# Turned rows of the first normalisation in the ring, of the third in Y; last mixture in twos with four buffers; start reordered

## The chip, the cores and the metric

The kernel runs on the 8 cores of one Trainium2 chip, as one launch. The metric is the device time of the slowest core in microseconds. The kernel before takes 578.14 us (median of 3 runs, 578.1 to 578.39).

## The reference, cut to what matters

Two transformer blocks with adaptive layer normalisation run on x of 16 batches, 512 rows and 128 columns, in float32. `c` gives per batch a shift, a scale and a gate for each half of a block.

```python
h = layernorm(x) * (1 + ca) + sa
x = x + ga * attention0(h)        # 8 heads of 64, softmax over 512 keys
h = layernorm(x) * (1 + cb) + sb
x = x + gb * experts0(h)          # best of 8 experts, 100 rows each, counted over all batches in order
h = layernorm(x) * (1 + ca1) + sa1
x = x + ga1 * attention1(h)       # 16 heads of 8, bias added behind the softmax, layernorm behind
h = layernorm(x) * (1 + cb1) + sb1
x = x + gb1 * mixture1(h)         # all 8 experts of 128 -> 512 -> 128 with SiLU, weighted by two softmaxes
```

Each core returns 2 of the 16 batches. The capacity of 100 rows per expert is counted over the batches ahead of it, so a core also runs the first block's attention on earlier batches until all experts are full.

## The kernel before, in words

**Batches.** A core walks a path of batches, k = 0 to 3 in the short path that ran here: two earlier batches only for their counts (k = 0, 1), then its own two (k = 2, 3). `path_steps` (L44) writes the order of all work out by hand, as one list of steps; every engine walks that one list and does its part of each step, so the list sets the order on each engine. Each engine waits on semaphores for what it reads and for what it overwrites.

**First attention.** A batch has 4 pairs of heads, p = 0 to 3. `ht` n turns the rows of normalisation n on TensorE into PSUM, from which ScalarE makes the rounded part hT (L898) and the full value (L899) and VectorE the rest (L1144). `ht` 0 is the first normalisation of a batch (ahead of attention 0), `ht` 1 the second (ahead of the experts), `ht` 2 the third (ahead of attention 1) and `ht` 3 the fourth (ahead of the mixture). `proj0` makes queries and keys of a pair, `max0` four times the products whose row maxima VectorE takes (L1155), `mt0` turns the maxima (L1561) so that ScalarE can copy them as a row (L926), `sc0` four times the scores with that row subtracted, of which ScalarE takes the exponential (L936), `pv0` the products with V in bank O, `z0` the sums. In `pair` (L62) the maxima of the next pair are spread between the scores of this one; in pair 2 of batch k stands `ht` 0 of batch k + 1, between `pv0` and the last `sc0`, and right behind come `mt0` of pair 3, `proj0` of the next batch, and `sc0` of pair 3.

**Second attention** has 4 groups of 4 heads for each of two batches, with `max1` (L1282), `mt1` (L1693) and `sc1` (L999). `ht` 2 of batch 2 stands in the last batch's pair 2 behind its third score block, that of batch 3 in group 2 of batch 2 (`before1`, L131).

**PSUM.** Seven of eight banks serve here as a ring of three units of two banks (`ring`, L454; NU = 3) and a single bank Y (L456); the eighth, O, takes the value products. `on_side` (L264) says which steps use Y: those in SIDE, `ht` 0 and `ht` 1, and `mt1` and `d1` of the first own batch. All other units take the ring in turn. A step that claims a unit (`claim`, L1474) waits on TensorE until the user of it three ring units earlier, or the last user of Y, has been read (`freed_by`, L587): a `max0` by VectorE, an `sc0` by ScalarE's exponential, an `ht` by ScalarE's second reading L899.

**Mixture.** For each batch 32 rounds: `gu` n makes gate and up products (6 matmuls, 512 columns); ScalarE copies one half to a buffer hs (L1034; NH = 3 buffers, taken in turn) and takes the tanh of the other (L1037), VectorE forms the gate's part (L1358), GpSimd multiplies (L859), and `down` n multiplies by the down weights (8 records of 128 columns). `gu` n stands two rounds ahead of `down` n. With every even `gu`, ScalarE (L1047) and VectorE (L1352) split the weights of the next two. The first own batch's mixture lies between steps of the last batch's second attention; the last batch's mixture runs alone to the end, in the order gu, down, gu, down, but for its last four: gu 30, gu 31, down 28, down 29, down 30, down 31. VectorE adds an expert's result every fourth round (L1417) and at down 25 folds in gate and residual (L1378, L1380).

**Start.** L143 lists the steps ahead of the first pair. `init` 6 multiplies the other modulation products into O (12 records) and ScalarE copies them (L886, L887); it stands between the first and second `max0`.

Of the kernel before, what the change touches and what calls it, by code (L numbers as in the profile page):

```python
# [33 lines left out]
E1, FF = 8, 512  # L34
FC = FF // P
TEMP = 0.1
NH = 3
NU = 3
NF = E1 * FC
WARM, WARM_VE, WARM_RSTD, WARM_HT = 16, 6, 4, 4  # L40
# [3 lines left out]
def path_steps(total):  # L44
# [3 lines left out]
    first, last = total - OWN, total - 1  # L48
    steps, mixture = [], []

    def add(k, *s):
        steps.append((k, s))

    def ahead(k, p):

        if p + 1 < PAIRS:
            return [(k, ("max0", p + 1, i)) for i in range(4)], (k, ("mt0", p + 1))
        if k < last:
            return [(k + 1, ("max0", 0, i)) for i in range(4)], (k + 1, ("mt0", 0))
        return [(first, ("max1", 0, i)) for i in range(8)], (first, ("mt1", 0))  # L60
# [58 lines left out]
    def project(k, p):  # L119

        k, p = k + (p + 2) // PAIRS, (p + 2) % PAIRS
        add(*((k, "proj0", p) if k <= last else (first, "proj1", p)))

    def after0(k, at):

        between = {(1, 0): [("out0",), ("ln", 1)], (1, 1): [("lnb", 1)], (1, 2): [("ht", 1)], (1, 3): [("gate0",)],
                   (2, 0): [("pos",)]}
        for s in between.get(at, ()):
            add(k, *s)

    def before1(k, at):  # L131

        for s in {(2, 0): [("ln", 2)], (2, 1): [("lnb", 2)], (2, 2): [("ht", 2)]}.get(at, ()):
            add(k, *s)
# [6 lines left out]
                steps.append(mixture.pop(0))  # L141

    for s in (("load",), ("init", 0), ("ln", 0), ("init", 1), ("lnb", 0), ("init", 5), ("ht", 0), ("scb",),  # L143
              ("init", 7), ("proj0", 0), ("v0", 0), ("max0", 0, 0), ("init", 6), ("max0", 0, 1), ("v0", 1),
              ("max0", 0, 2), ("max0", 0, 3), ("proj0", 1), ("init", 2)):
        add(0, *s)
    add(0, "mt0", 0)
    for k in range(total):
        for p in range(PAIRS):
            if k < last:  # L150
                pair(k, p)
                continue
            maxima, turned = ahead(k, p)
            prev = (k, p - 1) if p else (k - 1, PAIRS - 1)
            for jc in range(NC):
                add(k, "sc0", p, jc)
                if jc:
                    add(k, "sum0", p, jc)
                else:
                    if p == 0:  # L160
                        add(prev[0], "pv0", prev[1], NC - 2)
                    add(prev[0], "pv0", prev[1], NC - 1)
                if p == jc == 0:
                    add(k, "v0", 0)
                    add(k, "v0", 1)
                if jc:
                    add(k, "pv0", p, jc - 1)
                if jc == 1:
                    add(prev[0], "z0", prev[1])
                if jc in (1, 2):  # L170
                    n = len(maxima) // 2
                    steps.extend(maxima[n * (jc - 1):n * jc])
                if jc == 3:
                    steps.append(turned)
                    add(prev[0], "zt", prev[1])
                    add(prev[0], "rzb", prev[1])
                    project(k, p)
                after0(k - 1, (p, jc))
                before1(first, (p, jc))
            add(prev[0], "rz0", prev[1])  # L180
    groups = [(k, g) for k in range(first, total) for g in range(G)]
    for n, (k, g) in enumerate(groups):
        prev, nxt = groups[n - 1] if n else None, groups[n + 1] if n + 1 < len(groups) else None
        for jc in range(NC):
            for hp in range(2):
# [13 lines left out]
                if hp == 1:  # L199
                    if n == 0 and jc == 1:  # L200
                        for s in ("z0", "zt", "rzb"):
                            add(last, s, PAIRS - 1)
                    if n == 0 and jc == 2:
                        add(last, "rz0", PAIRS - 1)
                    if n == 0 and jc == 3:
                        after0(last, (1, 0))
                    if n == 1:
                        after0(last, (1, jc + 1) if jc < 3 else (2, 0))
                    if n == 2:
                        before1(last, (2, jc))  # L210
                    if prev and jc == 1:
                        add(prev[0], "nat", prev[1])
                    if n == G:
                        for s in ((), ("post1",), ("norm1",), ("gain1",))[jc:jc + 1]:
                            if s:
                                add(first, *s)
                            if jc == NC - 1:
                                add(first, "ln", 4)
                    if n == G + 1 and jc < 2:
                        add(first, "weights", 2 * jc)  # L220
                    if n == G + 1 and jc < 3:
                        add(first, *(("lnb", 4), ("ht", 3), ("route",))[jc])
                        if jc == 2:
                            mixture = mixture_steps(first)
# [6 lines left out]
    for s in (("pv1", G - 1, NC - 1), ("d1", G - 1), ("nat", G - 1), ("post1",), ("ln", 3), ("norm1", 0), ("norm1", 1), ("gain1",),  # L231
              ("ln", 4), ("lnb", 4, 0), ("lnb", 4, 1), ("ht", 3), ("route",)):
        add(last, *s)
        mix()

    rest, then = mixture[-2:], mixture_steps(last, True)
    steps += mixture[:-2] + [then[0], rest[0], then[1], rest[1]] + then[2:]
    return steps


def mixture_steps(k, ends=False):

    steps = []
    for n in range(NF + 2):
        if n < NF:
            steps.append((k, ("gu", n)))
        if n >= 2:
            steps.append((k, ("down", n - 2)))
    if ends:
        i = steps.index((k, ("gu", NF - 1)))  # L250
        steps[i - 1:i + 1] = steps[i], steps[i - 1]
    return steps


# [6 lines left out]
SIDE = {"gates", "mt0", "z0", "out0", "count", "full", "pos"}  # L261


def on_side(k, s, first):  # L264

    return s[0] in SIDE or (s[0] == "ht" and s[1] < 2) or (s[0] in ("mt1", "d1") and k == first)


class Batch:
# [8 lines left out]
class Path:  # L278
# [3 lines left out]
    def __init__(self, cols):  # L282
        self.cols, self.counted, self.last = cols, len(cols) - OWN, len(cols) - 1
        self.steps = path_steps(len(cols))

        self.batches = [Batch(self, k) for k in range(len(cols))]
        self.slot, self.before, last, n = {}, {}, [None] * (NU + 1), 0
        for use in self.steps:
            if use[1][0] in UNITS:
                u = NU if on_side(*use, self.counted) else n % NU  # L290
                n += u < NU
                self.slot[use], self.before[use], last[u] = u, last[u], use
        self.last_aside = last[NU]
# [33 lines left out]
class Chain:  # L327
# [5 lines left out]
    def add(self):  # L333
        self.n += 1
        return 1


def build_program(nc, x, cT, wmod, wqkv0, wout0, bout0, wg0, we0, be0, wqk1, wv1T, table, t_last,
                  gamma, beta, wr1, wgu1, wd1, counted, out):
    ctx = ExitStack()  # L340
    with ctx:
        def sb(name, shape, dt=F32):
            return ctx.enter_context(nc.sbuf_tensor(name, shape, dt))
# [69 lines left out]
        cw = sb("cw", [P, 2, NC, E1])  # L413
        hs = sb("hs", [P, NH, S])
        th = sb("th", [P, 2, S])
# [238 lines left out]
        def unit(ph, *s):  # L654
            return ring[ph.path.slot[ph.k, s]]
# [5 lines left out]
        def turn(ph, n):  # L661

            return (n if ph.first else NF + n) % NH

# [204 lines left out]
        def _(act):  # L869
# [152 lines left out]
            def gu(ph, n):  # L1022
                f = ph.k
                act.wait_ge(gu_ps.sem, gu_ps.at(ph.path, f, n))
                if ph.last and n == NF - 1:
                    act.wait_ge(hs_up.sem, hs_up.at(ph.path, f, n - 2))
                    act.activation(th[:, n % 2, :], unit(ph, "gu", n)[:, 0, :], TANH, scale=0.5).then_inc(th_up.sem, 1)
                    act.wait_ge(down_ps.sem, down_ps.at(ph.path, f, n - NH))
                    act.activation(hs[:, turn(ph, n), :], unit(ph, "gu", n)[:, 1, :], COPY, scale=0.5
                                   ).then_inc(s_copied, 1)  # L1030
                    return
                if n >= NH or not ph.first:
                    act.wait_ge(down_ps.sem, down_ps.at(ph.path, f, n - NH))
                act.activation(hs[:, turn(ph, n), :], unit(ph, "gu", n)[:, 1, :], COPY, scale=0.5)  # L1034
# [807 lines left out]
```

## Time and profile before

| what | us |
|---|---|
| median of 3 runs | 578.14 (578.1 to 578.39) |
| the profiled execution | 577.28 |
| its span on the slowest core (core 5) | 575.5 |
| spans of the 8 cores | 573.0 to 575.5 |
| TensorE busy on core 5 | 546.5 |

The profiled execution has 1.8 us outside its span and is 0.9 us under the median. A timeline row gives start, length, engine, line, operation, tiles, shapes and count; in brackets stand the engine's idle time before it and what ended it.

### The profile page before, as it was taken

The page shows a single profiled execution, that of the slowest core. Times are in us where ns is not written, and L with a number is a line of the kernel's source. Part 1 is how long each engine was busy: PE and PEld are TensorE (multiplying, and loading weights), DVE is VectorE, ACT ScalarE, POOL GpSimd, SP SyncE. Part 2 cuts the span into 40 slices and gives each one's busy share as a digit, 9 for nine tenths or more (in the row PEclk, how much of TensorE's full clock was granted, in tenths as well). Part 3 has the DMA queues.
Part 4 walks back from the last instruction along what each step waited for, and adds up shares of the span by engine and source line. Part 5 has one row for each costly group of instructions (what it writes and reads, how often), then busy time and mean ns, then how long its engine had stood idle before and what let it go on. Part 6 is the DMA issues. An engine that isn't in the chain of part 4 may idle for free.

```text
span 575.5 us, 8816 instructions; the slowest of 8 cores (573.0 to 575.5 us)
## 1 busy us (share of the span) xinstructions
PE 546.5 (95%) x3202; PEld 347.6 (60%) x3202; DVE 383.8 (67%) x688; ACT 333.4 (58%) x506; POOL 270.3 (47%) x223
## 2 busy tenths in 40 slices
PE   8899999999999999899998999999999998999997
PEld 7544556545654565344545445457667787888886
DVE  5767757887578557858576775884743356856455
ACT  4457655666476546545465656757466656655653
POOL 3167564757274546455232012505333455566664
PEclk9999999999999999899999999999999999999999
DMA  7047052002000000000000000000000000000000
GB/s 182 6 124 208 2 155 85 0 1 74 1 2 1 0 1 1 1 1 1 1 2 0 2 1 0 2 1 0 1 1 2 1 1 1 0 19 2 0 1 25
DMA packets 11473, 13.05 MB, mean 23 GB/s; under 512 B 1408, under 2 KB 8992, under 8 KB 11424
## 3 DMA queue, kind: packets, MB, share of 16 engines
q1 hardware_dynamic: 11424, 12.41, 7.7%
q8 instruction: 29, 0.48, 0.4%
q14 instruction: 20, 0.16, 0.1%
HBM read 11.86 MB, written 0.55 MB: 22 GB/s over the span
## 4 chain that ended last, share of the span: by engine, by line
PE 65%; DVE 18%; ACT 7%; issue 6%; POOL 3%; DMA 0%; SPq 0%; DVEq 0%; POOLq 0%; ACTq 0%
PE ring L1447 37%; PE O L1447 15%; PE Y L1447 9%; DVE nm L1282 3%; DVE nm L1155 3%; PE Y L1561 1%; DVE th L1358 1%; ACT th L1037 1%; DVE st L1117 1%; POOL hs L859 1%; ACT nrm L907 1%; DVE acc L1417 1%; POOL rstd L790 1%; ACT Pt L999 1%; DVE qk L1149 1%
## 5 line engine op out<-in xcount | busy, mean ns | idle before, releaser
L859 POOL TENSOR_TENSOR hs<-hs,th 128x512 f32<-128x512 f32 x63 | 93.3, 1482 | 96.1 <-DVE th L1358 96.1
L1447 PE MATMUL O<-Pt,V 128*64 128x512 f32 (+1 forms) x512 | 98.7, 610 | 0.0
L936 ACT ACTIVATE Pt<-ring 128x1024 f32<-128x1024 f32 x64 | 65.4, 1022 | 56.1 <-PE ring L1447 54.7
L1358 DVE SCALAR_TENSOR_TENSOR th<-th,ring 128x512 f32<-128x512 f32 x64 | 43.9, 687 | 74.9 <-ACT th L1037 74.5
L1447 PE MATMUL ring<-hT,w 128*128 128x512 f32 (+1 forms) x336 | 92.5, 410 | 0.7 <-ACT V L918 0.5
L1155 DVE TENSOR_REDUCE nm<-ring 128x2 f32<-128x1024 f32 x64 | 75.8, 1222 | 21.2 <-PE ring L1447 21.1
L804 POOL TENSOR_TENSOR PS<-PS,Pt 128x1024 f32<-128x1024 f32 x32 | 76.9, 2404 | 26.7 <-ACT Pt L936 24.9
L1447 PE MATMUL ring<-qk 64*128 64x512 f32 x512 | 83.5, 424 | 5.8 <-DVE nm L1155 4.0
L1282 DVE TENSOR_REDUCE nm<-ring 128x2 f32<-128x1024 f32 x64 | 76.0, 1221 | 19.4 <-PE ring L1447 19.1
L999 ACT ACTIVATE Pt<-ring 128x1024 f32<-128x1024 f32 x64 | 65.2, 1023 | 35.8 <-PE ring L1447 35.6
L1034 ACT ACTIVATE hs<-ring 128x512 f32<-128x512 f32 x63 | 37.5, 596 | 62.7 <-PE ring L1447 62.6
L1447 PEld LDWEIGHTS ring<-qk 64*128 64x128 f32 x512 | 43.4, 186 | 49.5 <-issue 24.5
L1447 PEld LDWEIGHTS ring<-hT,w 128*128 128x128 f32 (+1 forms) x336 | 58.0, 186 | 13.6 <-DVE hT L1144 1.2
L800 POOL TENSOR_TENSOR PS<-Pt 128x1024 f32<-128x1024 f32 x16 | 38.0, 2376 | 33.5 <-ACT Pt L936 28.2
L1447 PE MATMUL ring<-fT,w 128*128 128x512 f32 x192 | 52.4, 408 | 0.4 <-DVE w L1352 0.2
L1447 PE MATMUL ring<-qk,xs 96*128 96x512 f32 x128 | 42.7, 422 | 5.0 <-DVE nm L1282 3.0
L1447 PE MATMUL ring<-xs,qk 128*128 128x512 f32 x128 | 44.7, 430 | 2.1 <-ACT xs L989 0.8
L1447 PEld LDWEIGHTS Y<-wd,hs 128*128 128x128 f32 x320 | 41.5, 191 | 7.3 <-issue 4.0
L1447 PE MATMUL Y<-wd,hs 128*128 128x128 f32 x320 | 42.5, 276 | 2.4 <-DVE acc L1417 2.4
L790 POOL TENSOR_TENSOR rstd<-ve,neghalf 128x4 f32<-128x4 f32 x14 | 14.3, 1018 | 64.5 <-DVE ve L1126 64.5
L1447 PEld LDWEIGHTS ring<-fT,w 128*128 128x128 f32 x192 | 34.0, 188 | 15.1 <-issue 5.0
L1447 PEld LDWEIGHTS O<-Pt,V 128*64 128x64 f32 (+1 forms) x512 | 19.9, 122 | 37.2 <-issue 33.9
(208 smaller groups left out, 760.6 us busy)
## 6 DMA issues: line engine op xcount, KB each, us to landing
wgu<-wgu SPq DMA_DIRECT2D x8, 512.0 KB, 7.5
wd<-wd SPq DMA_DIRECT2D x8, 256.0 KB, 8.6
biasd<-tabx SPq DMA_DIRECT2D x1, 2048.0 KB, 10.6
xin<-x SPq DMA_DIRECT2D x4, 256.0 KB, 2.8
Pt<-wqkv SPq DMA_DIRECT2D x3, 256.0 KB, 5.0
out<-acc SPq DMA_DIRECT2D x4, 128.0 KB, 2.0
Pt<-wmod SPq DMA_DIRECT2D x2, 128.0 KB, 4.5
Pt<-wmod SPq DMA_DIRECT2D x1, 256.0 KB, 5.8
```

Source lines behind the costliest of these rows:

```text
L790: pool.tensor_tensor(rstd[:, :], ve[:, :], neghalf[:, :], ALU.pow).then_inc(pool_a.sem, pool_a.add())
L800: pool.tensor_tensor(PS[:, :, :], Pt[:, 0, :, :], Pt[:, 1, :, :], ALU.add).then_inc(ps0_up.sem, 1)
L804: pool.tensor_tensor(PS[:, :, :], PS[:, :, :], Pt[:, jc, :, :], ALU.add).then_inc(ps0_up.sem, 1)
L859: pool.tensor_tensor(hs[:, turn(ph, n), :], hs[:, turn(ph, n), :], th[:, n % 2, :], ALU.mult).then_inc(hs_up.sem, 1)
L907: i = act.activation(nrm[:, c, :], src[:, c, :], ID, bias=shift[:, c:c + 1], scale=rstd[:, c:c + 1])
L936: act.activation(Pt[:, jc, :, :], unit(ph, "sc0", p, jc)[:, :, :], EXP, scale=SCALE0).then_inc(p0_up.sem, 1)
L999: act.activation(Pt[:, n % 4, :, :], unit(ph, "sc1", g, jc, hp)[:, :, :], EXP, scale=SCALE1).then_inc(p1_up.sem, 1)
L1034: act.activation(hs[:, turn(ph, n), :], unit(ph, "gu", n)[:, 1, :], COPY, scale=0.5)
L1155: dve.tensor_reduce(nm0[:, k, 0:65:64], unit(ph, "max0", p, k)[:, :, :], X, ALU.max, negate=True).then_inc(max0_up.sem, 1)
L1282: dve.tensor_reduce(nm1[:, g % 2, 2 * half:2 * half + 2, h], unit(ph, "max1", g, k)[:, :, :], X, ALU.max, negate=True).then_inc(max1_up.se ...
L1358: dve.scalar_tensor_tensor(th[:, n % 2, :], th[:, n % 2, :], 1.0, unit(ph, "gu", n)[:, 0, :], ALU.add, ALU.mult).then_inc(gs_up.sem, 1)
L1447: return pe.matmul(o, lhsT, rhs, start=start, stop=stop, **k)
```

## The change

Four edits: NH goes from 3 to 4 (one more hs buffer); at the start `init` 6 goes from between the first two `max0` to behind `mt0`, and `v0` 1 goes from behind the second `max0` to behind the third; the last batch's mixture is ordered in twos (gu, gu, down, down); `ht` 0 of batches 1 to 3 goes to the ring and `ht` 2 of both own batches to Y. `ht` 0 of batch 0 stays in Y, `ht` 3 in the ring.

```diff
-NH = 3
+NH = 4
...
     for s in (("load",), ("init", 0), ("ln", 0), ("init", 1), ("lnb", 0), ("init", 5), ("ht", 0), ("scb",),
-              ("init", 7), ("proj0", 0), ("v0", 0), ("max0", 0, 0), ("init", 6), ("max0", 0, 1), ("v0", 1),
-              ("max0", 0, 2), ("max0", 0, 3), ("proj0", 1), ("init", 2)):
+              ("init", 7), ("proj0", 0), ("v0", 0), ("max0", 0, 0), ("max0", 0, 1), ("max0", 0, 2),
+              ("v0", 1), ("max0", 0, 3), ("proj0", 1), ("init", 2)):
         add(0, *s)
     add(0, "mt0", 0)
+    add(0, "init", 6)
...
-def mixture_steps(k, ends=False):
+def mixture_steps(k, twos=False):
...
-    if ends:
-        i = steps.index((k, ("gu", NF - 1)))
-        steps[i - 1:i + 1] = steps[i], steps[i - 1]
+    if twos:
+        steps = []
+        for n in range(0, NF + 2, 2):
+            if n < NF:
+                steps += [(k, ("gu", n)), (k, ("gu", n + 1))]
+            if n:
+                steps += [(k, ("down", n - 2)), (k, ("down", n - 1))]
     return steps
...
-    return s[0] in SIDE or (s[0] == "ht" and s[1] < 2) or (s[0] in ("mt1", "d1") and k == first)
+    return s[0] in SIDE or (s[0] == "ht" and (s[1] in (1, 2) or s[1] == k == 0)) or (s[0] in ("mt1", "d1") and k == first)
```

## Rows read from the trace of the kernel before

**Rows 1.** The page: shares of the chain that ended last, by engine

```profile
PE 65%; DVE 18%; ACT 7%; issue 6%; POOL 3%; DMA 0%; SPq 0%; DVEq 0%; POOLq 0%; ACTq 0%
```

**Rows 2.** Spans and granted TensorE clock of three of the cores

```profile
core 0: 573.3 us, clock 1.000
...
core 3: 574.8 us, clock 0.997
...
core 5: 575.5 us, clock 0.993
```

**Rows 3.** Timeline of core 5 at the start, 14.8 to 24.2 us

```profile
14.60 1.23 DVE L1149 TENSOR_TENSOR qk<-ring,qk 128x1024 fp32r<-128x1024 f32 x1 [1.88 <-ACT qk L922]
...
15.25 1.51 PE L1447 MATMUL O<-sT,Pt 128*128 128x16 f32 x12
...
19.28 2.36 DVE L1155 TENSOR_REDUCE nm<-ring 128x2 f32<-128x1024 f32 x2 [0.81 <-PE ring L1447]
...
19.91 1.66 PE L1447 MATMUL ring<-hT,w 128*128 128x512 f32 x6 [0.45 <-ACT V L918]
...
21.78 0.63 PE L1561 MATMUL Y<-ident,nm 128*128 128x128 f32 x4 [0.20 <-DVE nm L1155]
...
23.38 0.95 PE L1447 MATMUL ring<-qk 64*128 64x512 f32 x6 [0.97 <-ACT mrow L926]
```

**Rows 4.** Timeline of core 5 in batch 0, pair 2, 53 to 60 us

```profile
57.59 0.66 PE L1561 MATMUL Y<-ident,nm 128*128 128x128 f32 x4 [0.41 <-ACT h L899]
...
58.34 0.60 ACT L926 ACTIVATE mrow<-Y 128x512 fp32r<-128x512 f32 x1
```

**Rows 5.** Timeline of core 5 in batch 1, pair 2, 112 to 120 us

```profile
117.59 0.63 DVE L1144 TENSOR_TENSOR hT<-h,hT 128x512 fp32r<-128x512 f32 x1
...
118.28 0.30 PEld L1447 LDWEIGHTS ring<-hT,w 128*128 128x128 f32 x2 [0.32 <-DVE hT L1144]
```

**Rows 6.** Timeline of core 5 in batch 3, pair 2, 236.4 to 246 us

```profile
237.97 1.65 ACT L907 ACTIVATE nrm<-xres,shift,rstd 128x128 f32<-128x128 f32 x4 [2.82 <-POOL shift L792]
...
238.88 0.50 PE L1447 MATMUL ring<-qk 64*128 64x512 f32 x2 [0.63 <-DVE nm L1155]
239.53 1.00 ACT L936 ACTIVATE Pt<-ring 128x1024 f32<-128x1024 f32 x1
...
240.58 1.11 PE L1517 MATMUL ring<-ident,nrm 128*128 128x128 f32 x4 [1.21 <-ACT Pt L936]
...
241.63 1.65 PE L1447 MATMUL ring<-qk 64*128 64x512 f32 x6
```

**Rows 7.** Core 5 in one stretch: us, busy of PE, PEld, DVE, ACT, POOL, PEclk, DMA

```profile
241.00:247.00 6.00, 6.00 (x22) 3.06 (x21) 1.66 (x4) 2.78 (x4) 4.12 (x2) 0.51 0.00 0
```

**Rows 8.** Timeline of core 5 in group 2 of batch 2, 324.2 to 329.3 us

```profile
328.63 0.60 PE L1693 MATMUL Y<-ident,nm 128*4 128x128 f32 x4 [0.23 <-DVE nm L1282]
```

**Rows 9.** Timeline of core 5 in the last mixture, 556 to 572 us

```profile
557.86 1.65 PE L1447 MATMUL ring<-hT,w 128*128 128x512 f32 x6
...
558.98 0.68 DVE L1352 TENSOR_TENSOR w<-wgu,w 128x512 fp32r<-128x512 f32 x1
...
560.16 1.65 PE L1447 MATMUL ring<-hT,w 128*128 128x512 f32 x6
...
561.99 1.65 DVE L1380 TENSOR_TENSOR acc<-acc,xres 128x512 f32<-128x512 f32 x1
...
564.16 0.68 DVE L1352 TENSOR_TENSOR w<-wgu,w 128x512 fp32r<-128x512 f32 x1
...
564.99 3.03 PE L1447 MATMUL ring<-hT,w 128*128 128x512 f32 x12
...
567.85 0.60 PE L1447 MATMUL O<-wdg,hs 128*128 128x128 f32 x4
...
568.74 0.61 PE L1447 MATMUL O<-wdg,hs 128*128 128x128 f32 x4
```

**Rows 10.** Timeline of core 5 where the last mixture begins, 498.5 to 501 us

```profile
498.90 1.39 DVE L1352 TENSOR_TENSOR w<-wgu,w 128x512 fp32r<-128x512 f32 x1
```

## The prediction, made before the changed kernel was seen

> **What bounds the kernel now.** I read the chain first: TensorE holds 65% of it, VectorE 18% [rows 1], so an edit pays only where TensorE stands still and what stops it is what the edit moves. Then the spans of the cores [rows 2]: the metric is the slowest core, and core 5 is 2.2 us behind core 0, which never left full clock. Cores 1, 3, 4 and 5 ran for a while at half of it, the other four, at 573.0 to 573.3 us, did not. Then I matched the timeline's TensorE records to the steps and looked at each stretch that the four edits touch. Two neighbouring groups of matmuls overlap in the records, by 0.07 us where the kind changes; so a gap of 0.41 costs 0.48.
>
> **Start.** Now `init` 6 takes TensorE for 1.44 us, from 15.25 to the next maxima at 16.69, while VectorE is behind: it subtracts for the keys and queries until 15.83 (14.60 + 1.23) and takes the first maxima after that. `proj0` 1 starts at 19.91, held by ScalarE's copy of V; the last two maxima fill 19.28 to 21.64, so `mt0` starts at 21.78; the first scores start at 23.38 behind 0.97 us of idle TensorE, held by the copied row of maxima [rows 3]. After: the second `max0` starts at 15.9, when the ring unit of `proj0` 0 is free, the third right behind, so VectorE, 1.14 per maximum in an unbroken run (2.36 for two, less 1.22 for one), ends the third at 15.83 + 1.22 + 2 x 1.14 = 19.3. `v0` 1 needs only the first one's unit (17.0) and takes about 1.6 (17.12 to 18.73 now). `proj0` 1 now claims the third maxima's unit: 19.3, 0.6 earlier. The last maxima end near 20.4, before `proj0` 1 is done at 20.9, so `mt0` follows without a wait, 0.6 earlier than now, its row is copied 0.6 earlier too, and the scores can start near 22.75. The moved products fall into what was the idle 0.97: `mt0` ends its issue at 21.2, plus 1.44 is 22.7. Both ways come to **-0.6**. Bounds: 0 if copy and products queue up badly, -0.9 if the whole idle time goes. VectorE's gates and all behind them shift along.
>
> **`ht` 0 in the ring, three times.** Now `mt0` of pair 3 claims Y behind `ht` 0 and waits until ScalarE has read the turned rows twice: 0.41 + 0.07 = 0.48 us [rows 4]. In the ring, `ht` 0 claims the unit of the score block read over 0.5 us earlier; the last score block and `proj0` claim units of maxima already taken, the next scores that of `ht` 0, read before they can start; three units on, all is as before. For batch 0 the 0.48 comes free; the row of maxima is copied behind the exponential as now, until 58.94 [rows 4], and the scores could start at 59.1: **-0.4**. For batches 1 and 2, VectorE has the counting ahead of the low part of hT, which is ready at 117.59 + 0.63 = 118.22, and `proj0`'s last two weight loads wait for just that at 118.28 [rows 5]. `mt0` earlier only makes this wait longer: **0** for both, with the same pattern at batch 2. Bounds for the three: 0 and 3 x 0.48 = -1.4.
>
> **`ht` 2 in Y, twice.** In batch 3 it stands at 240.58 behind 1.21 us idle, and not for its rows (ready at 237.97 + 1.65 = 239.62), but for its ring unit, which holds scores whose exponential ends at 240.53 [rows 6]. Y is free by then, so `ht` 2 can run at 239.7, and the last score block, which takes over the old unit, starts at 240.6 and not 241.63. That is 1.03 on this core, at half clock; at full clock it is half, **-0.55**. `mt0` behind it finds Y read by 242.1, before its turn. In group 2 of batch 2 the score block behind it stops waiting for an exponential, but `mt1` at 328.63 waits for maxima that VectorE takes behind the low part of hT, and these stay where they are [rows 8]: **0**. Bounds: 0 and -1.4.
>
> **Mixture in twos.** One round, gu and down, takes 560.16 - 557.86 = 2.30. The trace has one piece in twos already: gu 30 and 31 take 567.85 - 564.99 = 2.86 and a down 568.74 - 567.85 = 0.89, so two such rounds 4.64 against 4.60 [rows 9]. Fewer changes between the kinds of matmul thus give nothing: **0** over 15 pairs, at worst 15 x 0.04 = +0.6. The fourth hs buffer is what keeps an odd gu's copy from waiting for a down that now stands behind it; with three it would have cost, with four it gives nothing by itself. One stall goes: the weight split for gu 30 ended at 564.84, as VectorE was in the residual addition (1.65 from 561.99), and gu 30 started at 564.99 where the rhythm asks for 564.75 [rows 9]. In twos the tanh ahead of it comes some 0.7 earlier: **-0.2**.
>
> By rows this is -0.6 - 0.4 - 0.55 - 0.2 = **-1.75 us** on a core at full clock.
>
> **The clock.** On core 5 the granted clock is 0.51 from 241 to 247 us, its lower level of 1.2 GHz [rows 7]. Ahead of the fall TensorE stood still for 0.63 us twice (the second time is shown) and then for 1.21, between short groups of maxima [rows 6]. Cores 1, 3 and 4 fell in the same place, core 0 with the same waits did not, so it is a near thing. The change cuts the 1.21 into about 0.3 and 0.3: idle 1.9 and not 2.5 us in that stretch. If the fall goes on every core, the slowest is one of today's 573.3: worth 1.5 against core 3, 2.2 against core 5 [rows 2]. I take 1.5, as the runs vary little and a fall as long as core 5's is one of four. The Trainium skill, "TensorE: Matmul & The Clock Gate", section "A second HAM failure mode: psum-queue depth-cycling", says that frequent short idles between groups of matmuls already make the clock swing between its levels; the trace agrees with its gaps of 0.63 to 1.21, and by this rule the 1.9 us left could still do it.
>
> **The cases.** The profiled execution is 577.28, its span 575.5; I subtract from the median of the runs, 578.14, which is 0.9 above it.
> - Forecast, 0.47: all terms hold and the clock stays up: 578.14 - 1.75 - 1.5 = **574.9**.
> - The clock still falls on some core, 0.33: 578.14 - 1.75 = 576.4. For it: half of the cores fell, and one of eight is enough. Against: a quarter less idle.
> - The terms are absorbed by VectorE, 0.12: if the start, like batches 1 and 2, is fixed by VectorE's queue and the second attention swallows `ht` 2, only 0.3 is left, with the fall as now: 577.8. For it: VectorE holds 18% of the chain. Against: no wait of VectorE's own in the rows ahead of 23.38 but on TensorE or ScalarE.
> - Slower, 0.08: in twos the weight splits collide with GpSimd's products. A split takes 0.68, but 1.39 at 498.90 [rows 10] where both engines were busy. Slack is 560.16 - (558.98 + 0.68) = 0.5 at most [rows 9]; past it every pair stalls. 1.39 would be 0.71 later, less 0.5 is 0.2 per pair, and with the residual addition's 1.65 it is 0.47. Over 14 pairs 3 to 6.6; with 4 in all: 578.14 - 1.75 + 4 = 580.4. Against: two gus still come per 4.6 us, and GpSimd's last product is done before the next split. The Trainium skill, "SBUF — State Buffer", section "Who interferes with whom", says that a VectorE instruction with two SBUF inputs and a GpSimd one that reads SBUF fully block each other; the 1.39 agrees with it.
>
> **How the numbers follow.** Range: below, the larger bounds at the start (-0.3 more) and core 5's fall (-0.7 more) give 573.9; above, the case with the clock's fall and half of the absorbed one, 577.5. The forecast's own range is 573.9 to 575.8. Of this kernel 0.2%, 1.2 us, can be told from no change. Faster by more: the first two cases and a part of the third, 0.82; the same 0.10; slower 0.08.
>
> **What would show it.** First scores at 22.8 instead of 23.38; no gap ahead of `mt0` of pair 3 in batch 0, but a longer wait in `proj0` for VectorE's L1144 in batches 1 and 2; `ht` 2 near 238.7 with the idle time behind it cut up; clock 1.000 on all cores; rounds of the last mixture still 2.3 us each, gu 30 without a wait. I am wrong if the splits L1352 grow beyond 0.7 in the last mixture, if `proj0` 1 at the start still waits for V or for its maxima past 19.5, or if some core's clock still falls near 240 us.

## The result, and the profile after

The changed kernel takes **575.2 us** (median of 6 runs, 574.32 to 576.0) against 578.14 of the kernel before on the same chip (577.99 to 578.42); the ratio is **0.9954, 95% interval 0.9944 to 0.9964**, so 2.1 to 3.2 us less. In the later comparison of the same two it is 0.9958 [0.9944, 0.9972]. The profiled execution took 576.0. Executions in which the cores of one die ran several per cent longer at a clearly lower clock are in no time, ratio or count below.

The granted clock of the cores of the changed kernel, to be read against [rows 2]:

```profile
core 0: 572.3 us, clock 1.000
core 1: 573.1 us, clock 0.997
core 2: 572.6 us, clock 0.997
core 3: 572.9 us, clock 0.999
core 4: 574.3 us, clock 0.997
core 5: 572.2 us, clock 0.996
core 6: 571.7 us, clock 1.000
core 7: 573.3 us, clock 0.997
```

The clock still falls on five cores, but none shows the 0.993 of core 5 before. (The 0.999 of core 3 comes from the end of the span, behind its last matmul.) The windows of core 4, the slowest (columns as in [rows 7]):

```profile
238.00:241.00 3.00, 1.62 (x8) 0.79 (x8) 3.00 (x4) 2.55 (x6) 2.65 (x3) 0.99 0.00 0
241.00:244.50 3.50, 3.44 (x12) 1.46 (x12) 2.67 (x3) 2.37 (x4) 2.60 (x2) 0.52 0.00 0
244.50:248.00 3.50, 3.50 (x22) 2.17 (x22) 0.99 (x3) 2.30 (x5) 2.16 (x1) 1.00 0.00 0
```

TensorE runs at 1.2 GHz from 241 to 244.5 and is back at 2.4 GHz in the next window; core 5 before stayed low for the whole of 241 to 247. I call the one a **short fall** (about 3.4 us) and the other a **long fall** (about 6.8 us).

**The chain** has moved a little from TensorE to VectorE against [rows 1]:

```profile
PE 63%; DVE 19%; ACT 7%; issue 7%; POOL 3%; DMA 1%; SPq 0%; ACTq 0%; POOLq 0%; DVEq 0%
```

**Start**, timeline of core 4, whose input landed 1.54 us later than on core 5 before (`ht` 0 at 11.42 against 9.88):

```profile
11.42 0.63 PE L1522 MATMUL Y<-ident,nrm 128*128 128x128 f32 x4
...
17.28 4.64 DVE L1160 TENSOR_REDUCE nm<-ring 128x2 f32<-128x1024 f32 x4
...
20.81 1.67 PE L1452 MATMUL ring<-hT,w 128*128 128x512 f32 x6 [0.16 <-DVE nm L1160]
...
22.32 0.60 PE L1566 MATMUL Y<-ident,nm 128*128 128x128 f32 x4
...
22.75 1.41 PE L1452 MATMUL O<-sT,Pt 128*128 128x16 f32 x12
...
24.28 0.50 PE L1452 MATMUL ring<-qk 64*128 64x512 f32 x2
```

VectorE takes the four maxima in one run of 4.64, `proj0` 1 comes 9.39 behind `ht` 0 (10.03 in [rows 3]), `mt0` without a wait, and the first scores 12.86 behind it, where before it was 23.38 - 9.88 = 13.50: 0.64 earlier.

**Batches 0 and 1, pair 2**, core 4: `mt0` of pair 3, then `proj0` at batch 1.

```profile
57.74 0.40 PE L1452 MATMUL ring<-mrow,onesr 64*128 64x512 f32 x2
58.06 0.42 PEld L1566 LDWEIGHTS Y<-ident,nm 128*128 128x128 f32 x4 [0.36 <-issue]
58.06 0.65 PE L1566 MATMUL Y<-ident,nm 128*128 128x128 f32 x4
...
118.12 0.63 DVE L1149 TENSOR_TENSOR hT<-h,hT 128x512 fp32r<-128x512 f32 x1
...
118.80 0.30 PEld L1452 LDWEIGHTS ring<-hT,w 128*128 128x128 f32 x2 [0.81 <-DVE hT L1149]
118.80 0.73 PE L1452 MATMUL ring<-hT,w 128*128 128x512 f32 x2 [0.38 <-DVE hT L1149]
```

The wait ahead of `mt0` in [rows 4] is gone at 58.06. In batch 1 the weight loads wait for the same subtraction as in [rows 5], 0.81 instead of 0.32: the gain is swallowed there.

**Batch 3, pair 2**, on core 6, whose clock stayed up:

```profile
238.24 0.50 PE L1452 MATMUL ring<-qk 64*128 64x512 f32 x2 [0.62 <-DVE nm L1160]
...
239.13 0.63 PE L1522 MATMUL Y<-ident,nrm 128*128 128x128 f32 x4 [0.39 <-ACT nrm L912]
...
239.95 0.97 PE L1452 MATMUL ring<-qk 64*128 64x512 f32 x6 [0.19 <-ACT Pt L941]
239.97 5.18 POOL L809 TENSOR_TENSOR PS<-PS,Pt 128x1024 f32<-128x1024 f32 x2 [0.35 <-ACT Pt L941]
...
241.28 1.63 DVE L1149 TENSOR_TENSOR hT<-h,hT 128x512 fp32r<-128x512 f32 x1 [0.83 <-ACT h L904]
...
242.09 0.66 PE L1566 MATMUL Y<-ident,nm 128*128 128x128 f32 x4
...
243.06 1.62 PE L1452 MATMUL ring<-hT,w 128*96 128x512 f32 x6 [0.31 <-DVE hT L1149]
```

The 1.21 of idle ahead of `ht` 2 [rows 6] is now 0.39 and 0.19. But the subtraction takes 1.63, and TensorE waits for it in `proj1` (243.06). The same pair in the kernel before, core 0, also at full clock:

```profile
241.26 2.37 POOL L804 TENSOR_TENSOR PS<-PS,Pt 128x1024 f32<-128x1024 f32 x1 [0.36 <-ACT Pt L936]
...
243.41 0.78 DVE L1144 TENSOR_TENSOR hT<-h,hT 128x512 fp32r<-128x512 f32 x1 [1.67 <-ACT h L899]
```

There it stood 2.15 behind the start of GpSimd's sum, and had it nearly to itself.

**Last mixture**, core 4:

```profile
558.72 3.05 PE L1452 MATMUL ring<-hT,w 128*128 128x512 f32 x12
...
561.60 1.95 PE L1452 MATMUL Y<-wdg,hs 128*128 128x128 f32 x16
...
562.13 0.68 DVE L1357 TENSOR_TENSOR w<-wgu,w 128x512 fp32r<-128x512 f32 x1
...
563.30 3.05 PE L1452 MATMUL ring<-hT,w 128*128 128x512 f32 x12
```

Two rounds take 563.30 - 558.72 = 4.58, against 2 x 2.30 [rows 9], or 4.57 to 4.58 by the starts of every second `gu` on other cores of the kernel before; `gu` 30 starts without a wait, and the split takes 0.68.

### The profile page after: what moved, and what is told of

It reads as the page before. It is cut to its first block, busy times and chain, and to the rows that moved or that the text cites. A ratio compares the mean times of both kernels' runs of the same rounds, so it can differ in the third digit from the quotient of the medians.

```text
span 574.3 us, 8815 instructions; the slowest of 8 cores (571.7 to 574.3 us)
## 1 busy us (share of the span) xinstructions
PE 544.9 (95%) x3202; PEld 347.2 (60%) x3202; DVE 385.0 (67%) x688; ACT 331.4 (58%) x506; POOL 270.9 (47%) x223
## 4 chain that ended last, share of the span: by engine, by line
PE 63%; DVE 19%; ACT 7%; issue 7%; POOL 3%; DMA 1%; SPq 0%; ACTq 0%; POOLq 0%; DVEq 0%
PE ring L1452 36%; PE O L1452 15%; PE Y L1452 9%; DVE nm L1160 4%; DVE nm L1287 3%; ACT th L1042 1%; DVE th L1363 1%; PE Y L1566 1%; ACT nrm L912 1%; DVE st L1122 1%; POOL rstd L795 1%; DVE qk L1154 1%; DVE acc L1422 1%; POOL hs L864 1%; ACT Pt L1004 1%
## 5 line engine op out<-in xcount | busy, mean ns | idle before, releaser
L1452 PE MATMUL ring<-hT,w 128*128 128x512 f32 (+1 forms) x336 | 89.0, 406 | 1.2 <-DVE hT L1149 0.8
L795 POOL TENSOR_TENSOR rstd<-ve,neghalf 128x4 f32<-128x4 f32 x14 | 14.8, 1056 | 65.5 <-DVE ve L1131 65.5
```

The lines of the kernel that those rows point to most:

```text
L795: pool.tensor_tensor(rstd[:, :], ve[:, :], neghalf[:, :], ALU.pow).then_inc(pool_a.sem, pool_a.add())
L1452: return pe.matmul(o, lhsT, rhs, start=start, stop=stop, **k)
```

## The experiments

**How they are read.** The metric is the slowest core's sum of three parts. From its first instruction to `ht` 0 a core needs 9.9 to 11.8 us, for its input, and from the last matmul to its end 3.6 to 5.1, for its output; both vary from core to core. The **stretch** between them, from the first matmul of `ht` 0 to the start of the last matmul, stays within 0.3 of its median on cores whose clock did the same. So I read the stretch on each core of the profiled execution, by its fall. The columns give the median of such cores in one profiled execution of each kernel; each long fall is a single core. The last column counts the executions in which at least one core's mean granted clock is under 0.995, the mark of a long fall; executions of the kernel before stand together, those of the changed kernel as well.

| kernel | stretch, no fall | short fall | long fall | executions with a long fall |
|---|---|---|---|---|
| before | 558.98 | 560.47 | 561.78 | 48 of 61 |
| start only | 558.45 | 559.96 | 561.25 | 9 of 11 |
| `ht` 0 in the ring only | none such | 560.10 | 561.29 | 9 of 11 |
| `ht` 2 in Y only | 559.00 | 559.82 | none such | 0 of 5 |
| twos and buffer only | none such | 560.44 | 561.72 | 9 of 11 |
| changed | 557.68 | 558.59 | none such | 0 of 12 |
| changed, `ht` 2 back | 557.82 | 559.32 | 560.42 | 9 of 9 |
| changed, three buffers | 558.01 | 558.70 | none such | 0 of 10 |
| changed, short sum | 557.13 | 558.72 | none such | 0 of 5 |
| changed, kept apart | 557.17 | 558.48 | none such | 0 of 5 |
| changed, filled | 557.69 | none such | none such | 0 of 5 |
| before, filled | 558.99 | none such | none such | 0 of 7 |
| changed, filled and kept apart | 557.18 | none such | none such | 0 of 5 |

**The end is not the same in all kernels**, and the stretch leaves it out. From the last matmul to the end of the span the cores need 3.79 on average in the kernel before and 4.06 in the changed one. The difference is in SyncE's issue of the last output transfer. Its two issues on cores 0 and 6 of the changed kernel, from the start of the first to the end of the second:

```profile
568.15 2.20 SPq L742 DMA_DIRECT2D out<-acc  x2
```

```profile
568.64 0.89 SPq L742 DMA_DIRECT2D out<-acc  x2
```

In the profiled executions the last issue takes 1.2 to 2.0 on 26 of 56 cores of the kernels with the twos and no matmuls of ones (3 of 8 with the twos and the buffer alone, 6 of 8 in two others), and at most 0.76 on all 56 cores of the others. Why, the runs don't settle. So part of what the stretch gains can be lost at the end.

**Four parts alone.** Each is the kernel before with one part of the change: the order of the start; `ht` 0 in the ring,

```diff
-    return s[0] in SIDE or (s[0] == "ht" and s[1] < 2) or ...
+    return s[0] in SIDE or (s[0] == "ht" and (s[1] == 1 or s[1] == k == 0)) or ...
```

`ht` 2 in Y,

```diff
-    return s[0] in SIDE or (s[0] == "ht" and s[1] < 2) or ...
+    return s[0] in SIDE or (s[0] == "ht" and s[1] < 3) or ...
```

and the twos with the fourth buffer. They ran on one chip, the kernel before at 578.29.

> Only the steps ahead of the first pair are reordered. Theory (the changed kernel's trace by steps): the first scores come 0.6 to 0.7 us after the first turned rows earlier and nothing later gives it back: median 0.5 to 0.8 below the kernel before. Rival (the products behind mt0 and the copies queue up, or VectorE gives it back later): within 0.2 of it.

Measured 577.32, ratio 0.9985 [0.9976, 0.9993]. The stretch is 0.5 shorter in each of the three columns.

> Only ht 0 of batches 1 to 3 goes to the ring. Theory: 0.45 us at batch 0, pair 2, and nothing in batches 1 and 2, where VectorE's low part of hT is what the projection waits for: 0.3 to 0.6 below the kernel before. Rival (each of the three stalls is saved in full): 1.4 below.

Measured 577.36, ratio 0.9985 [0.9976, 0.9994]. The stretch is 0.4 to 0.5 shorter. Step by step against the kernel before, pair 3's `mt0` is 0.46 and 0.42 earlier in batches 1 and 2 as well, and the scores behind it are where they were, within 0.04; the gain is batch 0's.

> Only ht 2 of both own batches goes to Y. Theory: on a core at full clock the last score block of pair 2 starts 0.55 to 0.6 earlier, and this is lost again by the projection behind it, since VectorE's subtraction of the low part now runs into GpSimd's sum and takes 1.6 us and not 0.7: 0 there; on a core whose clock falls 0.5 stays. If the fall gets rarer or shorter, the slowest core gains 1 or more. Rival A (my prediction): 0.55 on all cores. Rival B: no core gains, and the clock falls as before: within 0.2.

Measured 576.33, ratio 0.9968 [0.9955, 0.998]: the largest of the four. At full clock the stretch is what it was (559.00 against 558.98). Two cores of the profiled execution had a short fall and none a long one, and no execution had a long fall. So this part pays through the clock alone.

> Only the last mixture in twos, with four buffers. Theory: rounds stay 2.29 us per gu and down, the stall of 0.25 ahead of gu 30 goes: 0.1 to 0.3 below the kernel before. Rival (half of the changes between kinds of matmul gone are worth something): 1 or more below. Other rival (splits of weights collide with GpSimd's products): above the kernel before by 1 or more.

Measured 577.98, ratio 0.9994 [0.9985, 1.0003]. In the trace the twos drift later by 0.1 over the last mixture, and `gu` 30 comes without its wait of 0.25: from the first `gu` to `gu` 30 it is 64.13 against 64.28. The whole stretch is 0.03 to 0.06 shorter, and the end 0.24 longer on average (4.03 against 3.79): nothing that the time can tell.

**Unused matmuls that keep the clock up.** TensorE multiplies the matrix of ones into Y: in front of `ht` 2, four times in the kernel before and once in the changed one, and twice each ahead of the last two maxima of pair 3 (one multiplication is two records). It adds work that nothing reads.

```diff
+            def fill(ph, n):
+                pe.wait_ge(zc_up.sem, zc_up.at(ph.path, ph.path.last, 1))
+                for _ in range(n):
+                    mm(side[:, 0, 0:P], ones[:, :], ones[:, :])
...
+                if l == 2 and ph.first:
+                    fill(ph, 1)
...
+                if ph.last and p == 3 and k >= 2:
+                    fill(ph, 2)
```

> The changed kernel, with small matmuls of ones into Y while TensorE waits ahead of the last two maxima of batch 3, pair 3 (two each, 0.45 us) and ahead of ht 2 (one). Theory: the granted clock then falls on no core near 240 us, no matmul that matters comes later, and the slowest core gains what the fall cost: 0.7 to 1.2 below the changed kernel, 3.7 to 4.3 below the kernel before. Rival (the falls cost the metric nothing, or idle time there is not what makes them): as the changed kernel, 2.7 to 3 below the kernel before.

> The kernel before with the same fill: two matmuls of ones ahead of each of the last two maxima, four ahead of ht 2. Theory: no core's clock falls near 240 us, and the fall's cost in the kernel before shows: 1.3 to 2.3 below it. Rival (the fall is not what sets the slowest core): within 0.3 of it.

The changed kernel, filled, takes 574.44 (0.9944 [0.993, 0.9957]), the kernel before, filled, 576.11 (0.9969 [0.9956, 0.9982]), where the plain one takes 577.34. No core's clock is under 0.998 in any execution, where a short fall gives 0.997 or less, and the stretches are those of the column without a fall, 557.69 and 558.99: the matmuls cost nothing, and the idle time ahead is what lets the clock fall. All falls together cost the kernel before 1.2 us by the medians and 1.8 by the ratio (1.0 to 2.5). The changed kernel, filled, is 2.9 below the kernel before by the medians and 3.2 by the ratio, less than the 3.7 to 4.3 expected. At full clock everywhere the change is worth 576.11 - 574.44 = 1.7 by the times and 1.3 by the stretch.

**The collision.** Here GpSimd's sum of the third score block of pair 2 of the last batch covers 16 of 512 columns, so this part of a softmax's sum is left out.

```diff
+                    w = 16 if ph.last and p == jc == 2 else S
-                    pool.tensor_tensor(PS[:, :, :], PS[:, :, :], Pt[:, jc, :, :], ALU.add
+                    pool.tensor_tensor(PS[:, :, 0:w], PS[:, :, 0:w], Pt[:, jc, :, 0:w], ALU.add
```

> The changed kernel with GpSimd's third sum of batch 3, pair 2 cut to 16 of 512 columns; the other columns of that sum are left out. Theory: VectorE's subtraction L1149 behind ht 2 no longer meets it and takes 0.7 and not 1.6 us, the projection behind mt0 starts without its gap of 0.31, and 0.5 us more is saved on cores at full clock, 0 on those whose clock falls. Rival (the subtraction is late for another reason): gap and length stay.

Measured 575.43, ratio 0.9961 [0.9948, 0.9975]. The subtraction takes 0.69 instead of 1.63, and the stretch at full clock is 557.13, **0.55 shorter**. Cores with a fall stay at 558.72. The whole sum, held back instead, does the same with nothing left out:

```diff
+                    if ph.last and p == jc == 2:
+                        pool.wait_ge(hlo_up[2].sem, hlo_up[2].at(ph.path, ph.path.counted))
                     pool.tensor_tensor(PS[:, :, :], PS[:, :, :], Pt[:, jc, :, :], ALU.add
```

> The changed kernel, with GpSimd's sum of the third score block of the last batch's pair 2 held back until VectorE has written the low part of the third normalisation's turned rows. Theory (the lost ht 2 gain is the collision of these two): the subtraction takes 0.69 to 0.78 us and not 1.63, TensorE takes proj0 of pair 0 of batch 2 earlier, and the stretch from the first turned rows to the last matmul is 557.1 to 557.2 us on cores at full clock (changed kernel 557.68), as where the sum was cut short. Cores whose clock falls gain nothing: 558.6 to 558.7. The whole time, by the slowest core, within 0.4 us of the changed kernel. Rival (it was the shorter sum that mattered, not the collision): the sum, now late, holds the sums z0 or the buffers of the exponential, and nothing is gained at full clock: 557.7 or more.

Measured 575.53, ratio 0.9957 [0.9943, 0.9971]. Its timeline on core 2, at full clock:

```profile
241.36 0.69 DVE L1151 TENSOR_TENSOR hT<-h,hT 128x512 fp32r<-128x512 f32 x1 [0.82 <-ACT h L906]
...
242.22 2.38 POOL L811 TENSOR_TENSOR PS<-PS,Pt 128x1024 f32<-128x1024 f32 x1 [2.51 <-DVE hT L1151]
...
242.58 0.93 PE L1454 MATMUL ring<-hT,w 128*96 128x512 f32 x3
```

The subtraction is short, the sum starts 0.17 behind its recorded end, and `proj1` no longer waits: 557.17. So it was the collision, and not the size of the sum. Four cores still fell, with a stretch of 558.48, and as the slowest core sets the time, the whole gained nothing. The end was also longer here, 4.38 on average against 4.00 of the changed kernel measured beside it.

> As the one before, and with the unused matmuls in the idle time near 236 to 240 us that kept the clock up on all 8 cores. Theory: both gains add, all 8 cores at 557.1 to 557.3 us between the first turned rows and the last matmul, no core's clock falls, the kernel is 1.3 us faster than the changed one on this chip: ratio to before near 0.993 to 0.994. Rival (with more matmuls ahead, ht 2 comes later and the subtraction is not what ends the stretch): 557.6 to 557.8 on all cores, as in the filled kernel without the wait.

Measured **573.93, ratio 0.9935 [0.9921, 0.9948]**, beside 575.39 of the changed kernel on the same chip: all eight cores at 557.0 to 557.35. In the stretch both gains add; of the 1.46 in the time, 0.3 is a shorter end (3.68 against 4.00). Its timeline on core 3, with the ones in the gaps:

```profile
236.94 0.71 PE L1454 MATMUL Y<-ones 128*128 128x128 f32 x4
...
237.65 0.50 PE L1454 MATMUL ring<-qk 64*128 64x512 f32 x2
...
238.08 0.71 PE L1454 MATMUL Y<-ones 128*128 128x128 f32 x4
...
238.78 0.49 PE L1454 MATMUL ring<-qk 64*128 64x512 f32 x2
...
239.21 0.49 PE L1454 MATMUL Y<-ones 128*128 128x128 f32 x2
```

**Three buffers** in the changed kernel:

```diff
-NH = 4
+NH = 3
```

> The changed kernel with three hs buffers. Theory: the copy of each odd gu waits for a down behind it, 0.9 us later, which the slack of two gus and a down ahead of its own down takes up: within 0.3 of the changed kernel. Rival: the copy blocks ScalarE's tanh and the split of the next weights too, and each pair of rounds is 0.2 to 0.9 longer: 3 to 14 above it.

Measured 576.24, ratio 0.9977 [0.9968, 0.9987], where the changed kernel has 0.9954 and 0.9958: about 1 us slower, and not within the 0.3 expected. Step by step on cores at full clock it keeps pace with the changed kernel until `gu` 30, which is 0.30 later: ScalarE's copy of the `gu` ahead waits 0.74 for a down, and the split of the weights for `gu` 30 comes 0.64 later than in the changed kernel. The stretch is 0.33 longer without a fall and 0.11 with one; the end is longer too, 4.45 on average against 4.06.

**The changed kernel again, and with `ht` 2 back in the ring:**

```diff
-    return s[0] in SIDE or (s[0] == "ht" and (s[1] in (1, 2) or s[1] == k == 0)) or ...
+    return s[0] in SIDE or (s[0] == "ht" and (s[1] == 1 or s[1] == k == 0)) or ...
```

> The changed kernel itself, beside the others on this chip. Its ratio to before was 0.9954, a gain of 2.6 to 3.1 us. Theory (gain = 1.3 on every core, and 0.6 less for each fall of the clock that is left, and no long fall any more): 557.6 to 557.7 on cores at full clock, 558.6 on the cores whose clock falls, no long fall on any, ratio 0.995 to 0.997. Rival (the long falls were gone by chance in the first run): a core at 559.5 or more.

> The changed kernel, with the third normalisation's turned rows back in the ring. Theory (at full clock they are worth nothing, and their worth is that the clock's fall becomes rarer and shorter): 557.6 to 557.8 us on cores at full clock, but half of the cores or more fall, a short fall ends at 559.1 to 559.3, a long one at 560.4 to 560.6, and the whole is 0.6 to 1.8 us slower than the changed kernel: ratio to before 0.9975 to 0.999. Rival (it is the other edits that shortened the fall): cores that fall stay at 558.6, and the whole is within 0.3 us of the changed kernel.

The changed kernel took 575.39, 0.9958 [0.9944, 0.9972], with short falls alone, on 45 of 96 cores of its two sets of executions. With `ht` 2 back it took 577.27, 0.9994 [0.9984, 1.0003], so 1.9 us more, just beyond what I had written. At full clock it loses 0.14, on a core with a short fall 0.7, and a long fall is there in each of its 9 executions. It comes out level with the kernel before although the stretch of each class of its cores is 1.1 to 1.4 shorter. About 0.6 of that is lost at the end (4.38 on average against 3.79). That it had a long fall in every execution, the kernel before in 48 of 61, goes the same way: of the latter's, the 48 have a median of 578.14 and the other 13 one of 576.99, and on each of the two chips the difference is 1.1 to 1.2. The rest the runs don't settle.

## Why the prediction came out as it did

The time, 575.2, was forecast as 574.9, but two of the steps behind that number failed. That it came within 0.3 is in part luck: the 0.55 of `ht` 2 was missing at full clock, and a clock step forecast for a chip without falls came out nearly as large although the falls stayed.

- **Start, -0.6:** 0.64 by the rows, 0.53 alone. The chain of events was the one in the text: maxima in one run, `proj0` 1 0.64 earlier, the products in the idle time.
- **`ht` 0 in the ring, -0.4, 0, 0:** held. Batch 0 gained 0.47; in batches 1 and 2 the wait for the subtraction grew by as much as `mt0` was earlier.
- **`ht` 2 in Y, -0.55 at full clock: this step failed.** On core 6 it came as soon as forecast, and score block 3 too, 0.57 earlier. Then the turned rows' subtraction, now earlier, fell into GpSimd's sum, took 1.63 instead of 0.78, and gave all of it back: 0 at full clock. Keeping the two apart brings 0.51 to 0.55, the forecast's number. I had priced just this collision, but only for the weight splits of the mixture, and did not ask what GpSimd was doing when the subtraction would come. The Trainium skill, "SBUF — State Buffer", section "Who interferes with whom", says that a VectorE instruction with two SBUF inputs contends with a GpSimd one that reads SBUF, for a shared port pair that only one of them holds at a time; the trace agrees with 1.63 beside the sum and 0.69 without it.
- **Twos, 0 and -0.2:** a small drift later and -0.25 at `gu` 30, together -0.15. What was said of the fourth buffer held: with three a copy waits for a down, which costs 0.33 of stretch. The end, up to 1 us longer on some cores with the twos, was in no term.
- **The clock, -1.5 by no fall anywhere: this step failed too.** About half of the cores still fall (45 of 96). What went is the long fall: 48 of 61 executions before, 0 of 37 in all kernels with `ht` 2 in Y and no matmuls of ones, 36 of 42 in those without it. And a short fall became cheaper, 0.9 instead of 1.5, since on such a core `ht` 2's gain stays and the collision costs nothing: without it a fallen core's stretch is 558.48 or 558.72, with it 558.59. Kept apart, a short fall costs 558.48 - 557.17 = 1.3.

**The sum.** A core with a long fall before (561.78) and one with a short fall after (558.59) differ by 3.2, two with short falls by 1.9. With a long fall in 48 of 61 executions before, that is 0.79 x 3.2 + 0.21 x 1.9 = 2.9, less 0.3 for the longer end 2.6, an estimate, against 2.7 measured by the ratio. My 3.25 had the terms of the stretch right but for `ht` 2, and a clock step of about the right size for a wrong reason: the case "the clock still falls on some core", 576.4, was the one that came true, and it lacked that the fall gets shorter.

**The rivals.** "Absorbed by VectorE" holds for `ht` 2 and nowhere else. The splits colliding with GpSimd's products in twos did not come: 0.68, and 4.58 for two rounds. Alone, the parts make 0.53 + 0.4 + 0 + 0.03 = 1.0 of stretch at full clock (two of them known only on fallen cores), together 1.3. In the last mixture itself the twos give 0.15 alone as in the changed kernel; the rest of the difference is not settled.

Open: why of cores with the same waits, to 0.03 us, some fall and others don't.

## What to carry to other kernels

Where an edit makes an operation of VectorE with two SBUF inputs come earlier, look at what GpSimd runs at its new time, not at its old one; ordering the two by one wait gave back the whole 0.5 us. Where idle times of TensorE stand close together in a stretch, compare the granted clock of all cores there: cutting the longest idle time shortened the fall, and a few unused matmuls in the gaps removed it at no cost. As long as one core of eight falls, gains at full clock don't show in the time, so the two must be made together: 575.39 for the changed kernel, 575.53 with the wait alone, 574.44 with the ones alone, 573.93 with both. And where the time doesn't follow the stretch, look at the start and the end of each core too: here an edit in the middle came with an output up to 1 us longer.

## What the runs showed of the hardware that was not expected

- The clock's fall comes in two lengths only, about 3.4 and 6.8 us at 1.2 GHz. With idle times of 0.63, 0.63 and 1.21 ahead, long ones occur; with 0.63, 0.63, 0.39 and 0.19 none did, but short ones still on about half of the cores. The Trainium skill, "TensorE: Matmul & The Clock Gate", section "A second HAM failure mode: psum-queue depth-cycling", says that frequent short idles between groups of matmuls make the clock swing between its levels; the trace agrees, down to idle times of 1.84 us in all.
- A 128x512 subtraction on VectorE beside GpSimd's sum took 1.63, against 0.69 alone: 0.94 more, though the sum of 2.4 had begun 1.31 before.
- Going from gu, down to gu, gu, down, down halves the changes between the two kinds of matmul and gains nothing: 4.58 for two rounds, against 4.57 to 4.60.
- The issue of the last output transfer on SyncE took 1.2 to 2.0 on 26 of 56 cores in the profiled executions with the twos and no matmuls of ones, and at most 0.76 on the 56 cores of the others, though the work ahead of it at the end is the same.
